# The rare jobs' PSUM bank also takes chunks of the row maxima, and the jobs are spread and cut differently

### Which function is being tuned?

```python
# attention: t = 1024 rows, D = 512, 32 heads of 16, 8 key/value groups (4 heads share one), causal
q = dot(x, Wq); k, v = split(dot(x, Wkv))
scores = einsum('bhqd,bhkd->bhqk', q, k); scores = where(causal, -inf, scores)
weights = softmax(scores / sqrt(16))                      # minus the row maximum, all float32
x = layernorm(x + dot(einsum('bhqk,bhkd->bhqd', weights, v), Wo) + bo)
# ffn: one 512x512 matrix with eight rank-16 additions, folded into one matrix here
x = layernorm(x + dot(x, W.T) + bias + lora(x))
```

### What was edited?

MISC becomes a fourth bank of the ring when no job holds it: a job takes the oldest bank of the four, keeps it during its cycle and the one after, and chunks take the oldest of the banks that are not held. The places are fixed when the program is built. The jobs' cycles move: the first nine from every second cycle (0 to 16) to 3 ... 30, the steps of a row block from a spacing of 15 cycles to 16, with WO to T3 always three cycles apart and FF five (at the last block three) cycles behind T3. Q, WO and FF (12 matmuls each) are issued three matmuls behind each of the four heads; the other jobs in two parts, behind heads 1 and 3. The split of Wo moves 8 cycles later.

```diff
-    BLOCK_CYCLES = 15
+    BLOCK_CYCLES = 2 * 2 * TB
...
-    FILL = {2 * n: job for n, job in enumerate(LATER)}
+    FILL = dict(zip((3, 7, 11, 15, 18, 19, 23, 27, 30), LATER))
     for n, job in enumerate(STEPS):
         b, k = divmod(n, 6)
-        c = FIRST[G] + BLOCK_CYCLES * b + (0, 2, 4, 6, 9, 11)[k]
-        FILL[c + 1 if c in ROWS_AT else c] = job
+        at = (0, 2, 4, 7, 10, 15 if b < TB - 1 else 13)[k]
+        FILL[FIRST[G] + BLOCK_CYCLES * b + at] = job
...
-        POOL_AT.setdefault(4 * b + 11, []).append(("wo", b))
+        POOL_AT.setdefault(4 * b + 19, []).append(("wo", b))
...
-    WO_HIGH_AT = [4 * c + 9 for c in range(NC)]
+    WO_HIGH_AT = [4 * c + 17 for c in range(NC)]
...
+    MAX_BANKS, ST_BANKS = 3, 3
+    PV_BANK, MISC = 6, 7
+
+    def place_banks():
+
+        chunk_bank, chunk_behind, misc_bank, misc_behind = [], [], {}, {}
+        user = {bank: None for bank in (*range(MAX_BANKS), MISC)}
+        oldest = list(user)
+        held, until = None, -1
+
+        def take(bank, who):
+            behind, user[bank] = user[bank], who
+            oldest.remove(bank)
+            oldest.append(bank)
+            return behind
+
+        def take_misc(job, cyc):
+            late = cyc < 0 or cyc >= FIRST[NU - 1] - 6
+            assert not late or held in (None, MISC)
+            misc_bank[job] = held if held is not None else MISC if late else oldest[0]
+            misc_behind[job] = take(misc_bank[job], job)
+            return misc_bank[job], cyc + 1
+
+        def take_chunk(n, bank):
+            chunk_bank.append(bank)
+            chunk_behind.append(take(bank, n))
+
+        for n in range(DUE[0]):
+            take_chunk(n, n % MAX_BANKS)
+        held, until = take_misc(("rows", 0, 0), -1)
+        for cyc in range(NCYC):
+            if cyc > until:
+                held = None
+            for j, lot in enumerate(chunks_of_cycle(cyc)):
+                for n in lot:
+                    take_chunk(n, [bank for bank in oldest if bank != held][0])
+                if cyc in FILL and j == (0 if FILL[cyc][0] in LONG else 1):
+                    held, until = take_misc(FILL[cyc], cyc)
+            if cyc in ROWS_AT:
+                held, until = take_misc(("rows", ROWS_AT[cyc], 0), cyc)
+        return chunk_bank, chunk_behind, misc_bank, misc_behind
+
+    LONG = ("Q", "WO", "FF")
+    CHUNK_BANK, CHUNK_BEHIND, MISC_BANK, MISC_BEHIND = place_banks()
...
-            return PS[:, 3 + n % RING if n < NJOB_A else MISC, :]
+            return PS[:, 3 + n % RING if n < NJOB_A else MISC_BANK[JOBS[n]], :]
...
-                bank = PS[:, n % MAX_BANKS, :]
+                bank = PS[:, CHUNK_BANK[n], :]
...
+            def was_read(user):
+
+                if user in FREED_BY_JOB:
+                    pe.wait_ge(*freed(user))
+                elif user is not None:
+                    pe.wait_ge(max_read, user + 1)
...
-                if n >= MAX_BANKS:
-                    pe.wait_ge(max_read, n - MAX_BANKS + 1)
+                was_read(CHUNK_BEHIND[n])
...
-            def misc_free(job):
-
-                k = MISC_ORDER.index(job)
-                if k:
-                    pe.wait_ge(*freed(MISC_ORDER[k - 1]))
...
-            def third(part, count):
-                return range(count * part // 3, count * (part + 1) // 3)
-
-            def halves(bank, lhs, rhs, part):
+            def share(part, parts, count):
+                return range(count * part // parts, count * (part + 1) // parts)
+
+            def halves(bank, lhs, rhs, part, parts):
 
                 terms = [(c, a, b) for c in range(NC) for a, b in ((0, 0), (0, 1), (1, 0))]
-                for k in third(part, len(terms)):
+                for k in share(part, parts, len(terms)):
...
-            def filler(cyc, part):
+            def filler(cyc, head):
+
                 if cyc not in FILL:
                     return
                 kind, b, _ = job = FILL[cyc]
+                long = kind in LONG
+                if not long and head % 2 == 0:
+                    return
+                part, parts = (head, REP) if long else (head // 2, 2)
                 if job in JOB:
-                    pe_job(JOB[job], part)
+                    pe_job(JOB[job], part, parts)
                 else:
                     if part == 0:
-                        misc_free(job)
-                    pe_step(kind, b, MISC, part)
+                        was_read(MISC_BEHIND[job])
+                    pe_step(kind, b, MISC_BANK[job], part, parts)
             def accumulate(cyc):
@@ -1112,11 +1164,9 @@
                     for n in lot:
                         chunk_scores(n)
                     head_scores(cyc, j)
-                    if j % 2:
-                        filler(cyc, j // 2)
+                    filler(cyc, j)
                 if cyc:
                     accumulate(cyc - 1)
-                filler(cyc, 2)
                 if cyc in ROWS_AT:
                     turn_maxima(ROWS_AT[cyc])
             accumulate(NCYC - 1)
```

More of the change, by code:

```diff
@@ L214, in sem @@
             return ctx.enter_context(nc.semaphore(name))
-        MAX_BANKS, ST_BANKS = 3, 3
         WIDE = SCORE_BANKS[rows_cycle(NU - 1) + 1]
@@ L277, in postln_kernel @@
         PS = ctx.enter_context(nc.psum_tensor("PS", [P, 8, 512], F32))
-        PV_BANK, MISC = 6, 7
         scr_q = nc.dram_tensor("scr_q", (2, NC, NPART, P, HT), BF16).ap()
@@ L348, in postln_kernel @@
                                          for c in range(NCYC) if c in FILL or c in ROWS_AT]
+        FREED_BY_JOB = set(MISC_ORDER)
         def blocks(bank):
@@ L599, in turn_rows @@
                     act.wait_ge(nm_in, 16 * NPART * (u - 1))
-                nc.scalar.activation(NMR[0:NPART * REP, u % 2, :], PS[0:NPART * REP, MISC, :], ACT.Copy)\
+                nc.scalar.activation(NMR[0:NPART * REP, u % 2, :], PS[0:NPART * REP, MISC_BANK["rows", u, 0], :],
+                                     ACT.Copy)\
                     .then_inc(nm_rows, 1)
@@ L687, in _ @@
                 if kind == "T2":
-                    context_high(b, MISC)
+                    context_high(b, MISC_BANK[job])
                 if kind == "T3":
-                    x1_high(b, MISC)
+                    x1_high(b, MISC_BANK[job])
                 if cyc in ROWS_AT:
@@ L865, in _ @@
                 if kind in ("T1a", "T1b"):
-                    normalise_context(b, int(kind == "T1b"), MISC)
+                    normalise_context(b, int(kind == "T1b"), MISC_BANK[job])
                 if kind == "WO":
-                    first_residual(b, MISC)
+                    first_residual(b, MISC_BANK[job])
                 if kind == "FF":
-                    second_residual(b, MISC)
+                    second_residual(b, MISC_BANK[job])
                 for q, lot in enumerate(chunks_of_cycle(cyc)):
@@ L877, in _ @@
                         if kind == "T2":
-                            context_low(b, MISC)
+                            context_low(b, MISC_BANK[job])
                         if kind == "T3":
-                            x1_low(b, MISC)
+                            x1_low(b, MISC_BANK[job])
                         if kind in ("WO", "FF"):
@@ L911, in chunk_scores @@
                 k0 = h * HT if own else 0
-                if n >= MAX_BANKS:
-                    pe.wait_ge(max_read, n - MAX_BANKS + 1)
+                was_read(CHUNK_BEHIND[n])
                 for k, j in enumerate(heads):
-                    last = nc.tensor.matmul(PS[:, n % MAX_BANKS, k * width:(k + 1) * width],
+                    last = nc.tensor.matmul(PS[:, CHUNK_BANK[n], k * width:(k + 1) * width],
                                             QS[0:ROWS, u % SLOTS, j, qb * P:(qb + 1) * P],
@@ L918, in chunk_scores @@
                 last.then_inc(max_scores, 1)
-            def misc_free(job):
-                k = MISC_ORDER.index(job)
-                if k:
-                    pe.wait_ge(*freed(MISC_ORDER[k - 1]))
             def turn_maxima(u):
-                misc_free(("rows", u, 0))
+                was_read(MISC_BEHIND["rows", u, 0])
                 pe.wait_ge(nm_parts, u + 1)
                 for qb in range(TB):
-                    last = nc.tensor.matmul(PS[0:NPART * REP, MISC, qb * P:(qb + 1) * P],
+                    last = nc.tensor.matmul(PS[0:NPART * REP, MISC_BANK["rows", u, 0], qb * P:(qb + 1) * P],
                                             NMP[:, u % 2, qb, :, :].rearrange("p a j -> p (a j)"),
@@ L944, in halves, with pe_job @@
                 return last
-            def pe_job(n, part):
+            def pe_job(n, part, parts=3):
                 kind, h, c = JOBS[n]
@@ L952, in pe_job @@
                     if n >= NJOB_A:
-                        misc_free(JOBS[n])
+                        was_read(MISC_BEHIND[JOBS[n]])
                     elif n >= RING:
@@ L958, in pe_job @@
                         pe.wait_ge(x_in[h][c], 16)
-                    for b in third(part, TB):
```

(22 more changed lines are left out.)

### What does the profiler show before the change?

One profiled execution on the slowest core, in us unless ns is written; L12 is line 12 of the kernel. 1 busy time (PEld: TensorE's weight loads), 2 busy tenths in 40 slices (PEclk: granted clock), 3 DMA queues, 4 the chain that ended last, 5 costly groups with the idle time before them and its releaser, 6 DMA issues.

```text
span 381.5 us, 6606 instructions
## 1 busy us (share of the span) xinstructions
PE 348.7 (91%) x2172; PEld 170.5 (45%) x2173; DVE 268.6 (70%) x845; ACT 220.9 (58%) x414; POOL 116.4 (31%) x225
## 2 busy tenths in 40 slices
PE   6889789799989899999999979999999999988993
PEld 3666445354544334343433334343442443327882
DVE  3338655768789999897599866797879974206763
ACT  4472125458647777765567736667568576781342
POOL 2373133225344553423030130120322203320543
PEclk9899989899999999999999997999999999999997
DMA  7769992212110122001001010000000000000002
GB/s 242 198 174 261 224 221 61 83 45 84 44 34 12 43 53 61 17 3 43 2 29 43 1 45 0 27 3 1 3 0 30 3 2 1 2 27 2 0 27 83
DMA packets 20769, 21.33 MB, mean 56 GB/s; under 512 B 6080, under 2 KB 16256, under 8 KB 20736
## 3 DMA queue, kind: packets, MB, share of 16 engines
q1 hardware_dynamic: 20736, 20.92, 20.4%
HBM read 14.68 MB, written 6.03 MB: 54 GB/s over the span
## 4 chain that ended last, share of the span: by engine, by line
PE 62%; DVE 12%; ACT 8%; SPq 6%; issue 6%; DMA 3%; POOL 1%; DVEq 0%; POOLq 0%; ACTq 0%
PE PS L943 17%; PE PS L1078 14%; PE PS L915 11%; PE PS L1099 11%; DVE scrap L732 4%; ACT PB L671 3%; DVE MX L725 2%; SPq L436 2%; PE PS L1013 2%; PE PS L1005 2%; SPq L393 2%; DMA X<-in_L_attn_x_dram 1%; PE PS L1037 1%; DVE stats L822 1%; PE PS L989 1%
## 5 line engine op out<-in xcount | busy, mean ns | idle before, releaser
L671 ACT ACTIVATE PB<-PS 128x512 f32<-128x512 f32 (+1 forms) x304 | 156.5, 584 | 79.5 <-PE PS L1099 78.6
L1099 PE MATMUL PS<-QS,KS 99*128 99x512 bf16 (+3 forms) x384 | 120.9, 332 | 2.0 <-ACT PB L671 1.2
L732 DVE CUSTOM_DVE_ANT_0 scrap<-PS,mask 128x128 bf16<-128x128 f32 (+3 forms) x256 | 111.3, 486 | 16.3 <-PE PS L915 15.9
L915 PE MATMUL PS<-KS,QS 96*128 96x512 bf16 (+3 forms) x384 | 110.6, 332 | 11.0 <-DVE MX L732 8.2
L550 POOL TENSOR_SCALAR_AFFINE_SELECT PB<-PB 128x256 f32<-128x256 f32 x128 | 51.7, 409 | 177.4 <-ACT PB L671 176.8
L1078 PE MATMUL PS<-PB,VX 128*32 128x512 f32 (+3 forms) x768 | 82.3, 501 | 2.1 <-POOL PB L550 1.5
L725 DVE TENSOR_REDUCE MX<-PS 128x1 f32<-128x512 f32 x128 | 81.0, 682 | 4.1 <-PE PS L915 3.9
L915 PEld LDWEIGHTS PS<-KS,QS 96*128 96x128 bf16 x384 | 35.0, 99 | 62.8 <-DVE MX L732 24.4
L1099 PEld LDWEIGHTS PS<-QS,KS 99*128 99x128 bf16 x384 | 36.4, 99 | 42.7 <-ACT PB L671 21.9
L943 PE MATMUL PS<-XT,WQ 128*128 128x512 f32 x144 | 42.8, 436 | 3.6 <-DVE WQ L856 3.1
L943 PEld LDWEIGHTS PS<-XT,WQ 128*128 128x128 f32 x144 | 27.9, 202 | 12.0 <-issue 4.9
(11 more groups left out here) (76 smaller groups left out, 277.4 us busy)
## 6 DMA issues: line engine op xcount, KB each, us to landing
scr_q<-parts SPq DMA_DIRECT2D x8, 384.0 KB, 3.0
QS<-scr_q SPq DMA_DIRECT2D x16, 192.0 KB, 3.0
X<-in_L_attn_x_dram SPq DMA_DIRECT2D x8, 256.0 KB, 6.2
QS<-scr_q SPq DMA_DIRECT2D x16, 128.0 KB, 3.0
out_dram<-TC SPq DMA_DIRECT2D x8, 256.0 KB, 2.0
RAW<-in_L_attn_Wq_dram SPq DMA_DIRECT2D x1, 1024.0 KB, 8.2
QS<-scr_q SPq DMA_DIRECT2D x16, 64.0 KB, 3.2
RAW<-in_L_attn_Wo_dram SPq DMA_DIRECT2D x1, 1024.0 KB, 6.6
```

What stands on the lines that cost most here:

```text
L671: nc.scalar.activation(PB[:, cyc % NP_BUF, heads[0]:heads[-1] + 1, d * P:HT], PS[:, score_bank(e), 0:len(heads) * (HT - d * P)] .rearrange ...
L732: last = nc.vector.tensor_tensor_reduce(out=scrap[:, n % 2, (j - j0) * width:(j - j0 + 1) * width], in0=bank[:, j - j0, :], in1=mask[:, HT ...
L915: last = nc.tensor.matmul(PS[:, n % MAX_BANKS, k * width:(k + 1) * width], QS[0:ROWS, u % SLOTS, j, qb * P:(qb + 1) * P], KS[0:ROWS, g, k0 ...
L1099: last = nc.tensor.matmul(PS[:, score_bank(e), place * width:(place + 1) * width], KS[0:NROW, u % G, kb * P:(kb + 1) * P], QS[0:NROW, u % ...
```

### How long did it take before?

| | |
|---|---|
| median of 3 runs | 383.25 us (379.66 to 384.96) |
| profiled execution | 383.37 us, span 381.5 us |
| TensorE matmul busy | 348.7 us (91%) |
| VectorE busy | 268.6 us (70%) |
| ScalarE busy | 220.9 us (58%) |
| GpSimd busy | 116.4 us (31%) |
| mean granted TensorE clock | 0.973 |

### What happened to the run time?

The kernel now needs 3.8% less time.

The changed kernel takes 368.1 us (median of 4 runs, 367.52 to 368.89) against 383.35 us before (median of 4 runs): 15.25 us less, a ratio of 0.9617 with a 95% interval of 0.9545 to 0.9688. The profiled execution has a span of 366.4 us (381.5 before) at a mean granted clock of 0.981 (0.973 before).

What follows compares the result with a forecast made beforehand. In the 96 cycles TensorE was taken to set the pace, VectorE close behind. 383.25 - 2.2 (T3's wait) - 1.5 (clock) - 3 (fourth bank and spread jobs) - 0.5 (FF) = 376.05, so 376 us; range 370 to 383.

Steps and rivals of the forecast that it cites:

- the new parts: Long jobs in four groups: 12 more head-job switches cost 1.8 us; short jobs save about as much with two groups.
- The places: Jobs' new cycles keep three cycles between steps, move block 3's FF and spread early jobs: 2.2, 0.5, part of 3 us.
- the wait of the transpose T3: TensorE at 227.80, row block 1, waits 2.16 us for normalised rows; three cycles' spacing everywhere takes 2.2 us off.
- the last FF: FF of block 3 moves from cycle 88 to 93, towards 335:345 where TensorE and VectorE have room: 0.5 us.
- The load of VectorE: Jobs spread over the first 32 cycles instead of 17 unload VectorE where at 95%; 3 us together with the fourth bank.
- The clock: Granted clock 0.83 in the stretch with T3's wait loses 3.4 us; cause not shown, 1.5 us counted.
- The shared bank: Fourth bank relieves chunks' weight loads, 28.6 us waiting for maxima but much hidden; 3 us together with spreading the jobs.
- The other side: Chunks and jobs wait for each other's readers: 0.15 us in 60 cycles, 9 us, 385 us; slower by over 2%: 0.06.

### Why was the prediction wrong?

The prediction was 376 us with a range of 370 to 383; the kernel took 368.1 us. The direction was right, the gain of 15.25 us was twice the 7.2 us forecast, and the time lies outside the range.

- **The step that failed: the new parts, taken as a matter of switching costs alone and counted as zero.** The prediction set 1.8 us for one more group per long job against as much saved on the short jobs. What the parts changed was where a job ends. Before, the last part of each of the 33 jobs (the projections, transposes and ffn steps that are interleaved with the attention cycles) stood behind the accumulation, with which a cycle ends on TensorE; now all stand in front of it. This is the main cause of the measured gain: the changed kernel with nothing but the last part put back behind the accumulation took 376.7 us instead of 368.1, a loss of 8.6 us of the 15.25. With the old number of parts, but all of them in front of the accumulation, it took 368.6 us, 8.2 us less than with the last part behind in the same round of runs; so short groups and the number of switches matter little: 0.5 us against the changed kernel, which is inside the spread of the runs. Undoing the whole cut cost 9.8 us (377.9 against 368.1), and 10.4 us with the old banks (379.9 against 369.5).
- **How it works, as far as is shown.** ScalarE copies a job's result ahead of the next cycle's exponentials, and VectorE works on that copy ahead of most of the next maxima, each in program order. A job that ends in front of the accumulation is copied while TensorE accumulates; one that ends behind it is copied while the next scores come in, and these then wait. With the old parts ScalarE stood still 2.01 us and VectorE 2.36 us at one projection (nothing and 0.56 us in the changed kernel), and maxima behind it came 0.9 us late. Over the cycles up to 328 us ScalarE stood 11.9 us for finished jobs with the last part behind, against none. TensorE lost time at a bank not yet read where the transposes of T1a follow the ffn step FF in the next cycle: their weight loads waited 2.0 us for VectorE's step on FF, against none. Of 7.4 us lost in the cycles, 5.1 us lie in the 33 cycles that have a job, 2.3 us of these at the four T1a; so late exponentials and maxima in the cycles that follow are not the whole of it. Work between the last head and the accumulation does not explain it by itself either: with the old parts a part of each job lies there too, and the kernel took 377.9 us. How the rest divides is not shown.
- **It could be read before the change, on ScalarE.** From 54 to 344 us ScalarE waited 6.4 + 2.8 + 2.5 + 1.6 = 13.3 us for TensorE in front of copies of finished jobs. The prediction looked only at TensorE's waits.

```profile
ACT parts L589 <- PE PS L943: 6.4, 4, 2.2
...
ACT XT L614 <- PE PS L1013: 2.8, 4, 0.8
ACT XT L584 <- PE PS L991: 2.5, 2, 1.3
...
ACT XT L620 <- PE PS L1013: 1.6, 3, 0.7
```

- **The places, counted at 2.2 us for the wait of the transpose T3, 0.5 us for the last FF, and a share of 3 us for the evener load.** The 2.16 us wait did go, as forecast. With the old places and the rest of the change the kernel took 373.4 us, so they are worth 5.3 us; alone, without the new parts and banks, only 1.9 us (379.9 against 381.8). Part of the difference is the wait of T1a for the FF of the cycle before: it is in the kernel with the new places alone (2.0 us of weight loads) and not in the changed kernel. The half microsecond of the last FF was not measured by itself.
- **The load of VectorE was read at the wrong place.** The prediction held that spreading the first nine jobs unloads VectorE where it is at 95%, from 136 to 156 us. But these jobs lay in cycles 0 to 16, which end at 117.6 us, where VectorE had more room; 136 to 156 us are cycles 25 to 33, where none of the nine lay:

```profile
54.00:76.00 22.00, 19.66 (x111) 10.74 (x109) 14.04 (x61) 10.67 (x20) 6.32 (x12) 0.95 0.41 84
76.00:96.00 20.00, 19.31 (x134) 9.54 (x133) 14.31 (x58) 12.85 (x26) 7.97 (x14) 0.97 0.20 62
96.00:116.00 20.00, 17.86 (x130) 8.85 (x130) 16.03 (x67) 11.25 (x22) 8.49 (x15) 1.00 0.16 41
```

The third busy time of a row is VectorE's: 14.04 of 22, 14.31 and 16.03 of 20 us. Its load is evener after the change (17.57 us from 136 to 156 us), but not for the reason given, and what that alone is worth was not measured.

- **The clock, counted at 1.5 us.** The stretch at 0.83 has no counterpart after. But that the wait caused it is not confirmed: in the kernel with the old places the same wait of 2.16 us is followed by 20 us at a granted clock of 1.00. Executions of one kernel differ in this: of 13 runs of the kernel before beside the experiments, three had a mean clock of 0.968 and took 383.9 to 384.7 us, four had 0.980 and took 381.4 to 381.8 us, while ten runs with nothing but the new places all had 0.977 or more. Against the median of those 13, 381.8 us, the changed kernel's gain would be 13.7 us, so 1.5 us of the 15.25 may be the draw of the runs.
- **The shared bank, counted with the load of VectorE at 3 us.** The reasoning that much of the 28.6 us of weight-load waits is hidden was right: with the old banks put back, those waits are 27.1 us from 54 to 325 us (9.7 us in the changed kernel), and the kernel takes 369.5 us, 1.4 us more, less than the two intervals tell apart.
- **The other side.** A chain of waits between chunks and jobs in the shared bank, with 385 us, did not come: TensorE's waits for maxima in the changed kernel are 0.2 + 0.2 us from 76 to 325 us.

### What carries over to other kernels?

When an engine interleaves rare jobs with a main stream, and other engines consume both in program order, look at where a job ends relative to the points at which its consumers take it up, not at how finely it is cut. Put the last part in front of work whose result nobody needs yet (here the accumulation), so that the consumers take up the job while that work runs. Look for it in the consumers' waits, even when the producer looks busy, and test it, as those waits are not the price either. A large sum of weight-load waits is no price by itself: test it by taking the wait away.

### What was not expected of the hardware?

The granted clock did not follow the wait: after 2.16 us of idle TensorE it was at the lower level for some 7 us in the kernel before (granted clock 0.50 from 228 to 234 us; scores of 128x512 at 0.63 us from 228.47 us, 0.38 us again from 235.66 us) and at full level throughout in the kernel with the old places. And with the chunks back in three banks of their own, their weight loads waited 27.1 us for maxima against 9.7 us, and the time moved by 1.4 us. The matmuls behind them waited 1.4 us against 0.4 us, so most of the waiting of the weight loads lay beside matmuls that still ran.
